# The token stage's turn: weighing a tile's values ahead of turning the next tile's probabilities

## The edit

In TensorE's list of each turn `weigh` moves ahead of `turn_probs` and `turn_x3`; the lists of the other engines stay as they are.

```diff
                 at(hidden, HIDDEN)
+                at(weigh, WEIGH)
                 at(turn_probs, SCORE)
                 at(turn_x3, FORWARD)
-                at(weigh, WEIGH)
                 if u > 0:
                     at(turn_queries, 0)
```

## What the kernel has to compute

```python
x = layer_norm(x, g_norm); q = x @ Wq; k, v = split(context @ Wkv)
k = concat([null_k, k]); v = concat([null_v, v])       # 78 keys per head
attn = softmax(mask(q @ k.T * scale))                  # 16 heads
out = layer_norm((attn @ v) @ Wout, g_out)
```

## The kernel as it stood

| | |
|---|---|
| time, median of 3 runs | 962.8 us (962.78 to 962.84) |
| profiled execution, its span | 963.3 us, 961.5 us |
| TensorE busy (PE) | 942.3 us, 98% |
| VectorE, ScalarE, GpSimd busy (DVE, ACT, POOL) | 603.7, 530.4, 212.9 us |
| chain that ended last, by engine | PE 92%, DVE 4% |
| PE, DVE, ACT busy from 600 to 700 us, inside the stage | 99.68, 83.52, 66.93 us |
| granted TensorE clock there | 1.00 |
| scores of the first and of the last tile start | 468.3, 724.3 us |

### Its profile

The page is one execution under the profiler, slowest core; times in us unless marked ns, Lnnn a source line. Parts: engine busy times, 40 slices in busy tenths (PEclk is TensorE's granted clock), DMA queues, the critical chain, the costliest instruction groups (busy, mean ns, idle before and its releaser), DMA issues.

```text
span 961.5 us, 17270 instructions
## 1 busy us (share of the span) xinstructions
PE 942.3 (98%) x6355; PEld 597.0 (62%) x6370; DVE 603.7 (63%) x1747; ACT 530.4 (55%) x1337; POOL 212.9 (22%) x376
## 2 busy tenths in 40 slices
PE   8999999999999999999999999999999899999997
PEld 4544445455444444455787877777776576878885
DVE  2557555576555555555438888888887534566776
ACT  3456565655656656555546576666665432345552
POOL 0040000000000000020223334343432211146665
PEclk9999999999999999999999999999999999999998
DMA  9310101001013100002301102101001221011100
GB/s 318 145 40 23 39 24 19 27 23 40 23 39 89 40 22 24 20 5 77 117 19 55 56 1 77 56 19 59 1 7 61 82 88 42 29 40 34 44 23 33
DMA packets 25895, 47.66 MB, mean 50 GB/s; under 512 B 2365, under 2 KB 16724, under 8 KB 24916
## 3 DMA queue, kind: packets, MB, share of 16 engines
q1 hardware_dynamic: 25812, 46.56, 14.6%
HBM read 31.87 MB, written 14.68 MB: 48 GB/s over the span
## 4 chain that ended last, share of the span: by engine, by line
PE 92%; DVE 4%; POOL 1%; issue 1%; ACT 1%; POOLq 0%; DVEq 0%
PE a_ps_p L635 17%; PE a_ps_o L711 14%; PE a_ps_s L673 10%; PE t_ps_c L1433 7%; PE t_ps_w L1413 6%; PE t_ps_a L227 5%; PE t_ps_s L2025 3%; PE t_ps_o L2044 3%; PE a_ps_o L1001 3%; PE a_ps_s L979 3%; PE a_ps_p L694 3%; PE t_ps_w L1421 2%; PE t_ps_f L2063 2%; PE t_ps_x L1492 1%; PE t_ps_c L1474 1%
## 5 line engine op out<-in xcount | busy, mean ns | idle before, releaser
L782 ACT ACTIVATE a_probs<-a_probs,a_negmax 128x1024 f32<-128x1024 f32 (+7 forms) x256 | 195.2, 763 | 160.4 <-DVE a_negmax L837 160.4
L837 DVE CUSTOM_DVE_ANT_0 a_probs<-a_ps_s,a_hide 128x1024 f32<-128x1024 f32 (+3 forms) x128 | 130.8, 1022 | 46.8 <-PE a_ps_s L673 46.8
L711 PE MATMUL a_ps_o<-a_probs,a_v_s 128*64 128x512 f32 (+3 forms) x768 | 138.0, 494 | 1.6 <-DVE a_v_s L849 1.2
L635 PE MATMUL a_ps_p<-a_xt,a_w 128*64 128x512 f32 x488 | 112.8, 592 | 1.5 <-DVE a_negmax L837 1.5
L673 PE MATMUL a_ps_s<-a_q_t,a_k_t 64*64 64x512 f32 (+7 forms) x1024 | 103.3, 509 | 0.0
L711 PEld LDWEIGHTS a_ps_o<-a_probs,a_v_s 128*64 128x64 f32 x768 | 48.5, 136 | 81.1 <-issue 64.9
L1413 PE MATMUL t_ps_w<-k_wk,t_nt 128*128 128x390 f32 (+1 forms) x192 | 70.4, 516 | 0.0
L823 DVE TENSOR_TENSOR a_v<-a_ps_p,a_bv 128x512 f32<-128x512 f32 x31 | 21.4, 692 | 77.1 <-PE a_ps_p L635 77.1
L635 PEld LDWEIGHTS a_ps_p<-a_xt,a_w 128*64 128x64 f32 x488 | 34.5, 137 | 55.4 <-issue 51.2
L1580 ACT ACTIVATE t_pr<-t_ps_w,t_mx 128x78 f32<-128x78 f32 x256 | 60.1, 335 | 15.2 <-DVE t_mx L1697 14.9
L1433 PE MATMUL t_ps_c<-k_vw,t_pt 128*128 128x256 f32 x300 | 67.3, 379 | 0.0
(11 more groups left out here) (240 smaller groups left out, 1664.4 us busy)
## 6 DMA issues: line engine op xcount, KB each, us to landing
d_heads<-a_out SPq DMA_DIRECT2D x16, 512.0 KB, 2.8
t_heads<-d_heads SPq DMA_DIRECT2D x8, 1024.0 KB, 5.4
a_w<-in_a_w SPq DMA_DIRECT2D x8, 384.0 KB, 3.9
x_wkv<-in_w_t SPq DMA_DIRECT2D x2, 1024.0 KB, 11.6
t_xb<-in_x SPq DMA_DIRECT2D x8, 256.0 KB, 5.6
d_x<-t_x SPq DMA_DIRECT2D x4, 512.0 KB, 6.6
a_xb<-d_x SPq DMA_DIRECT2D x2, 1024.0 KB, 8.6
d_x<-a_x SPq DMA_DIRECT2D x16, 128.0 KB, 1.7
```

Of the source, the lines that this page charges most:

```text
L635: mm = pe.matmul(bank[cols, at:at + (P if which == V else hi - lo)], held[:, of * DH:(of + 1) * DH], moving, start=e == 0, stop=e == DC - 1)
L711: mm = pe.matmul(ps_o[rows, lo:hi], v_s[:, j % PB, rows], probs[:, j % PB, h, lo:hi], start=j == 0, stop=last)
L782: nc.scalar.activation(probs[:, j % PB, h, kt * P:S], probs[:, j % PB, h, kt * P:S], ACT.Exp, bias=negmax[:, m % 2, j, h:h + 1], scale=-1. ...
L837: nc.vector.tensor_tensor_reduce(to, held, hidden, -1.0, 3.4e38, ALU.add, ALU.min, negmax[:, m % 2, j, h:h + 1]).then_inc(maxed, 1)
```

## Timing with the edit

New time over old: 1.0082, so slower.

The kernel takes 971.34 us after the change (971.02 to 971.7) against 962.82 us before, 8.5 us more. The ratio of the runs is put at 1.0082, 95% interval 1.0069 to 1.0094; the two medians alone give 1.0088. Against thirteen later runs of the kernel before, which took 963.24 us (962.77 to 964.06), it is 8.1 us more. The profiled executions have spans of 969.9 and 961.5 us, 8.4 us apart.

What follows compares the result with a forecast made beforehand. TensorE was taken to bound the token stage. Twelve full turns at 1.0 us (12.0), about 0.65 without x3 and about 0.7 for the first weighing, less about 0.7 in the last turn, gave +12.7: 975.5 us, range 971.5 to 979.

Steps and rivals of the forecast that it cites:

- The bound: Token stage: TensorE, busy 99.68 of the 100 us from 600 to 700, sets the time, so gaps on it are lost.
- The mechanism: Each turn: ScalarE copies x3, probabilities, queries in that order; values wait for x3's copy, scores for the queries', about 1.0 us.
- The size of the wait in a full turn: Between turning x3 and the next scores' first weight load, TensorE was to stand about 1.0 us per turn.
- 2.7 us of copying: ScalarE's chain after turning x3: 0.47 to copy start, copies 0.38 + 1.40 + 0.37, and some 0.05 handover.
- 1.6 us of TensorE's steps: TensorE's work left from turning x3 to the scores' first weight load: 603.07 - 597.00 - 4.49 us.
- Twelve turns at 1.0: Twelve full turns of the token stage, each losing 1.0 us, were to add 12.0 us.
- The turns at the edges: Outside the twelve full turns: about 0.65 us without x3, about 0.7 at the first weighing, about 0.7 back in the last.
- The first weighing: The first turn's weighing, moved early, meets freshly folded values and was to cost about 0.7 us.
- The turn without x3: The turn with tile 1's weighing, where no x3 is turned, was to cost about 0.65 us.
- The first turn with x3: Counted among the twelve full turns, so it was to lose 1.0 us.
- The last turn: With no next tile filling the queue, TensorE had idled about 1 us for GpSimd; the turn was to return about 0.7 us.

## Afterwards

### Why the prediction held in its direction and missed its range

The prediction said slower, 975.5 us, with a range from 971.5 to 979. The kernel took 971.34 us, 8.5 us more than before instead of 12.7, just under the range.

**The main cause.** With the weighing moved ahead, only 1.75 us of short TensorE steps lie between the turning of x3 (the tile's output of this stage) and the next scores, while 2.42 us pass from the start of that turning until ScalarE has copied x3, the probabilities and the queries, in that order, and the scores' first weight load starts. TensorE, which has no slack in these turns, waits the rest: 0.68 us in each of eleven turns, 7.45 of the 8.5 us. With x3 alone turned ahead of the probabilities, and the weighing still early, a turn took 16.71 us and the kernel 961.93 against 963.24 us for the kernel before: the loss was gone. With ScalarE's copy of the queries alone put ahead of the probabilities', the scores no longer waited, the values still did by 0.48 us, and the kernel took 968.9 us.

**The bound: right.** TensorE was taken as the bound of a turn and its gaps as lost time. That held: it was busy for 99.68 of 100 us before. The share after, 98.54, shows only about 0.2 us a turn of the 0.68 lost (the ends of matmuls are modelled); the starts of the steps show it all.

**The mechanism: right.** The prediction named ScalarE's order of copies, the values waiting for x3 and the scores waiting for the queries. The trace after shows both waits, 0.48 and 0.17 us at the weight loads, and no other new one in a full turn.

**The size of the wait in a full turn: the step that failed.** It was put at about 1.0 us, as 2.7 us of copying less 1.6 us of TensorE's steps (the difference is 1.1), and measured 0.68. Both numbers were made of whole durations. The 2.7 us added copies end to end, but a copy of 0.37 us is followed by the next after 0.27 us (605.39 to 605.66), and the last two copies overlap likewise (606.77 + 0.29 against a start at 606.93). From the turning of x3 to the scores' load it was 2.42 us. The 1.6 us took off 4.49 us for the weighing, whose end is modelled; the next step started 4.32 us after the weighing did, which leaves 1.75. By starts, 2.42 less 1.75 gives 0.67 us. Twelve turns at 1.0 instead of 0.68 are 3.8 us too much, which by itself brings 975.5 down to about 971.7.

The Trainium skill bears on this in Perfetto Trace Analysis, section DVE / Act Engine Instruction: an instruction's profiled time runs on to the acknowledgement of its writes, while the next may begin to fetch once the first has finished executing. The trace agrees: ScalarE's copies overlap by 0.10 us (0.37 long, 0.27 apart).

**The turns at the edges: off, by another 0.7 us together.** The first weighing, which needs freshly folded values, was put at 0.7 us and cost 0.79. The turn without x3 was put at 0.65 and cost 0.08, although the scores did wait there for the queries' copy, 0.44 us at the matmuls. The first turn with x3 was counted as a full loss and cost nothing. In those two turns the kernel before had itself waited for GpSimd's normalised probabilities, 0.61 and 0.80 us at the weight load, which the early weighing covers; the prediction had let such a wait count in the last turn only. The last turn gave back 0.27 us instead of 0.7, because there too the values then waited for x3's copy, 0.46 us at the matmuls; with x3 turned ahead of the probabilities they did not, and that turn gave back 1.05 us (15.17 instead of 16.22).

**What is left.** The traces differ by 0.69 us ahead of the change's first step; other executions show as much without any change there, and runs of the kernel before alone spread from 962.77 to 964.06 us, so it is not put down to the change. Behind the stage the traces come 0.3 us closer again, which is left open.

### What to carry to other kernels

When a long step of a saturated engine is moved, ask what ran under it: here 4.3 us of weighing had covered a row of copies on ScalarE, and after the move the queue had nothing long behind the last thing that ScalarE waits for. The remedy here was to produce in the order in which the other engine consumes, x3 ahead of the probabilities, so that the first copy starts while the next operand is still being turned: 961.93 us instead of 971.34. And add up a row of small instructions by the distances between their starts, not by their durations.

### What the runs showed of the hardware

What a turn paid here for a late operand was the wait of the weight load, not the idle time of the matmul behind it. With the changed order the values' load waited 0.48 us and their matmul 0.24; where that was the only wait (the queries copied ahead of the probabilities) the turn grew by about 0.47 us, and where the load waited 0.91 and the matmul 0.67 (the probabilities copied ahead of x3) by about 0.9 us. In both cases the matmuls' row shows 0.24 us less idle time than the weight load's. The ends of matmuls in the trace are modelled, which may be why; no run tests it.

Where other work is left to run, a load's wait can cost next to nothing: in full turns the load for the turned probabilities had waited about 0.16 us for GpSimd before the change, and without that wait (weighing early, x3 turned ahead of the probabilities) a turn shortened by only 0.02 to 0.04 us.
